# A graph layer whose VectorE passes over two SBUF operands are split into pieces

### What does this kernel compute?

```python
h = jnp.maximum(_layernorm(x), 0.0)
msg = jax.nn.relu(h[src] + edge_attr)
aggr = jax.ops.segment_sum(msg, dst, num_segments=N)
z = h + aggr
z = jax.nn.relu(z @ W1 + b1) @ W2 + b2
return x + (h + jax.nn.relu(z))
```

### What does the change do?

Each two-operand pass over SBUF becomes several instructions over 1, 2 or 5 rows of 96 a partition; the last piece carries the semaphore. The row factors of the normalisation are copied to PSUM first, and the two passes that apply them read them there. The sum `xk + hk` (L855), one instruction before, is spread over the ends of three groups.

```diff
+    ADD = 2
+    PIECES = 5
...
+        rstd_ps = const_ps[:, 256:256 + TK]
+        shift_ps = const_ps[:, 320:320 + TK]
+        e_rstd_ps = const_ps[:, 384:384 + EG]
+        e_shift_ps = const_ps[:, 392:392 + EG]
...
-            def scale_rows(out_rows, in_rows, rstd, shift, done):
-
-                then(nc.vector.tensor_tensor(out_rows, in_rows, rstd.unsqueeze(2).broadcast_to(in_rows.shape),
+            def scale_rows(out_rows, in_rows, rstd, shift, rstd_ps, shift_ps, done):
+
+                nc.vector.tensor_copy(rstd_ps, rstd)
+                then(nc.vector.tensor_copy(shift_ps, shift))
+                then(nc.vector.tensor_tensor(out_rows, in_rows, rstd_ps.unsqueeze(2).broadcast_to(in_rows.shape),
                                              ALU.mult))
-                nc.vector.tensor_tensor(out_rows, out_rows, shift.unsqueeze(2).broadcast_to(in_rows.shape),
+                nc.vector.tensor_tensor(out_rows, out_rows, shift_ps.unsqueeze(2).broadcast_to(in_rows.shape),
                                         ALU.add).then_inc(done, 1)
...
-                    nc.vector.tensor_tensor(msg[s][:, :], msg[s][:, :], hsrc[s][:, :], ALU.add).then_inc(summed[s], 1)
+                    for j in range(0, EG, ADD):
+                        part = slice(j * D, (j + ADD) * D)
+                        added_up = nc.vector.tensor_tensor(msg[s][:, part], msg[s][:, part], hsrc[s][:, part],
+                                                           ALU.add)
+                    added_up.then_inc(summed[s], 1)
...
-                nc.vector.tensor_tensor(h_rest[:, 0:(k1 - k0) * D].rearrange("p (k d) -> p k d", d=D),
-                                        hk[:, k0 * D:k1 * D].rearrange("p (k d) -> p k d", d=D),
-                                        table[:, k0:k1, 0, :], ALU.subtract).then_inc(wave_rest, 1)
+                for k in range(k0, k1, PIECES):
+                    e = min(k + PIECES, k1)
+                    last = nc.vector.tensor_tensor(
+                        h_rest[:, (k - k0) * D:(e - k0) * D].rearrange("p (k d) -> p k d", d=D),
+                        hk[:, k * D:e * D].rearrange("p (k d) -> p k d", d=D), table[:, k:e, 0, :], ALU.subtract)
+                last.then_inc(wave_rest, 1)
...
-            nc.vector.tensor_tensor(xk[:, :], xk[:, :], hk[:, :], ALU.add).then_inc(xh_done, 1)
+                n = g - (NS + 1)
+                for k in range(n, TK, NS - 1):
+                    part = slice(k * D, (k + 1) * D)
+                    last = nc.vector.tensor_tensor(xk[:, part], xk[:, part], hk[:, part], ALU.add)
+            last.then_inc(xh_done, 1)
```

More of the change, by code:

```diff
@@ L691, in _ @@
                 rows = lambda v: v[:, cols.start * D:cols.stop * D].rearrange("p (k d) -> p k d", d=D)
-                scale_rows(rows(hk), rows(xk), rstd[:, cols], shift[:, cols], scaled)
+                dve.wait_ge(scale_ready, b + 1)
+                scale_rows(rows(hk), rows(xk), rstd[:, cols], shift[:, cols], rstd_ps[:, cols], shift_ps[:, cols],
+                           scaled)
             for k, (j0, j1) in enumerate(lists):
@@ L732, in row_moments @@
                 rows = hsrc[s][:, :].rearrange("p (j d) -> p j d", d=D)
-                scale_rows(rows, rows, e_rstd[s][:, :], e_shift[s][:, :], e_scaled[s])
+                dve.wait_ge(e_scale_done[s], 1)
+                if s:
+                    dve.wait_ge(e_scaled[s - 1], 1)
+                scale_rows(rows, rows, e_rstd[s][:, :], e_shift[s][:, :], e_rstd_ps, e_shift_ps, e_scaled[s])
             dve.wait_ge(consts, 5)
@@ L768, in group @@
                     dve.wait_ge(e_scaled[s], 1)
-                    nc.vector.scalar_tensor_tensor(msg[s][:, :], hsrc[s][:, :], 0.0, msg[s][:, :], ALU.max, ALU.add
-                                                   ).then_inc(summed[s], 1)
+                    for j in range(0, EG, ADD):
+                        part = slice(j * D, (j + ADD) * D)
+                        added_up = nc.vector.scalar_tensor_tensor(msg[s][:, part], hsrc[s][:, part], 0.0,
+                                                                  msg[s][:, part], ALU.max, ALU.add)
+                    added_up.then_inc(summed[s], 1)
                 elif last:
@@ L811, in low_part @@
                 k0, k1 = batches[b]
-                nc.vector.tensor_tensor(table[:, k0:k1, 2, :],
-                                        h_rest[:, 0:(k1 - k0) * D].rearrange("p (k d) -> p k d", d=D),
-                                        table[:, k0:k1, 1, :], ALU.subtract).then_inc(wave_lo, 1)
+                for k in range(k0, k1, PIECES):
+                    e = min(k + PIECES, k1)
+                    last = nc.vector.tensor_tensor(
+                        table[:, k:e, 2, :], h_rest[:, (k - k0) * D:(e - k0) * D].rearrange("p (k d) -> p k d", d=D),
+                        table[:, k:e, 1, :], ALU.subtract)
+                last.then_inc(wave_lo, 1)
             group(0, 0, FIRST)
```

### Where does the old version spend its time?

The page is one execution under the profiler, slowest core; times in us unless marked ns, Lnnn a source line. Parts: engine busy times, 40 slices in busy tenths (PEclk is TensorE's granted clock), DMA queues, the critical chain, the costliest instruction groups (busy, mean ns, idle before and its releaser), DMA issues.

```text
span 963.0 us, 19738 instructions
## 1 busy us (share of the span) xinstructions
PE 817.5 (85%) x6623; PEld 651.5 (68%) x6623; DVE 604.0 (63%) x883; ACT 420.8 (44%) x1108; POOL 722.2 (75%) x744
## 2 busy tenths in 40 slices
PE   0256989889989999889899999889989998999984
PEld 0135777767767777767777777767767776777773
DVE  6865856666666566656666665665675666656651
ACT  3885433443443344334434443443444344434432
POOL 6887877777777777777777777777777777777773
PEclk9966999999999999999999999999999999999995
DMA  8423574433433443343333333433433343343321
GB/s 214 133 65 94 182 199 99 99 80 97 101 83 96 101 101 84 95 100 96 82 101 98 94 90 94 101 84 93 101 84 94 100 101 87 92 101 100 85 69 33
DMA packets 91574, 96.38 MB, mean 100 GB/s; under 512 B 47084, under 2 KB 65902, under 8 KB 90917
## 3 DMA queue, kind: packets, MB, share of 16 engines
q1 hardware_dynamic: 67470, 58.48, 22.2%
q0 software_dynamic: 23488, 36.08, 17.1%
q10 hardware_dynamic: 598, 1.60, 0.7%
HBM read 88.87 MB, written 7.22 MB: 100 GB/s over the span
## 4 chain that ended last, share of the span: by engine, by line
POOL 68%; issue 24%; ACT 1%; PE 1%; DVE 1%; POOLq 1%; DMA 0%; SPq 0%; DVEq 0%
POOL hsrc L429 68%; ACT pick L523 0%; ACT sums L557 0%; POOLq L457 0%; DMA hsrc<-h_rows,idx 0%; PE tr_ps L997 0%; DMA idx<-src 0%; PE tr_ps L1033 0%; POOLq L100 0%; ACT pick L527 0%; DVE e_stats L726 0%; PE win_ps L986 0%; POOLq L460 0%; DVE msg L769 0%; DVE hsrc L667 0%
## 5 line engine op out<-in xcount | busy, mean ns | idle before, releaser
L429 POOL DMA_INDIRECT hsrc<-h_rows,idx x709 | 693.3, 978 | 216.1 <-issue 215.8
L1014 PE MATMUL row_ps<-table,choose 128*128 128x288 bf16 x4753 | 613.5, 290 | 26.1 <-DVE choose L750 25.8
L1014 PEld LDWEIGHTS row_ps<-table,choose 128*128 128x128 bf16 x4753 | 465.1, 99 | 157.3 <-DVE choose L750 26.8
L750 DVE TENSOR_TENSOR choose<-col_ids,const_ps 128x3200 bf16<-128x3200 bf16 x194 | 338.9, 1785 | 12.1 <-PE row_ps L1014 6.7
L532 ACT ACTIVATE msg<-msg 128x768 f32<-128x768 f32 x103 | 86.8, 843 | 506.3 <-DVE msg L784 505.1
L784 DVE TENSOR_TENSOR msg<-msg,hsrc 128x768 f32<-128x768 f32 x100 | 96.8, 968 | 290.1 <-DMA hsrc<-h_rows,idx 290.0
L986 PE MATMUL win_ps<-pick,msg 128*96 128x80 f32 x1660 | 169.6, 258 | 66.7 <-ACT msg L532 63.5
L523 ACT ACTIVATE pick<-node_id,less_rel 128x80 f32<-128x80 f32 x830 | 219.0, 346 | 0.0
L986 PEld LDWEIGHTS win_ps<-pick,msg 128*96 128x96 f32 x1660 | 158.1, 172 | 89.3 <-issue 85.8
L527 ACT ACTIVATE pick<-pick 128x640 f32<-128x640 f32 x104 | 76.5, 736 | 3.3
L761 DVE TENSOR_REDUCE hsrc<-row_ps 128x96 f32<-128x288 f32 x97 | 43.7, 451 | 0.0
(11 more groups left out here) (101 smaller groups left out, 146.4 us busy)
## 6 DMA issues: line engine op xcount, KB each, us to landing
msg<-edge_attr SPq DMA_DIRECT2D x103, 336.0 KB
hsrc<-h_rows,idx POOLq DMA_INDIRECT x709, 2.5
src_all<-src SPq DMA_DIRECT2D x97, 64.0 KB, 3.0
msg<-edge_attr SPq DMA_DIRECT2D x103, 48.0 KB
xh_rows<-xk SPq DMA_DIRECT2D x1, 2352.0 KB
xk<-xh_rows SPq DMA_DIRECT2D x1, 2304.0 KB
out<-hk SPq DMA_DIRECT2D x24, 96.0 KB
idx<-src SPq DMA_DIRECT2D x103, 3.5 KB
```

Of the source, the lines that this page charges most:

```text
L429: nc.gpsimd.indirect_dma_start(out=hsrc_s[:, j * D:(j + 1) * D], out_offset=None, in_=h_rows, in_offset=bass.IndirectOffsetOnAxis(ap=idx_s ...
L750: nc.vector.tensor_tensor(choose[:, k0:k1, :], col_ids[:, k0:k1, :], src_ps.unsqueeze(1).broadcast_to([P, k1 - k0, P]), ALU.is_equal).then ...
L1014: last = nc.tensor.matmul(row_ps[s % 2][:, 0:PARTS * D], choose[:, k, :], table[:, k, :, :].rearrange("p c d -> p (c d)"), start=(k == 0), ...
```

### What were the times without the change?

| what | value |
|---|---|
| time, median of 3 (range) | 963.78 us (962.38 to 966.0) |
| the profiled execution: its time, its span | 965.0 us, 963.0 us |
| granted TensorE clock, mean | 0.953 |
| busy: PE, DVE, ACT, POOL | 817.5, 604.0, 420.8, 722.2 us |
| chain that ended last: POOL, "issue" | 68%, 24% of the span |
| gathers of L429: min, median, max | 940, 944, 5976 ns, 709 of them |
| gathers of L440 | 24, 26.6 us in all |
| store of `h` (L357), issue to landing | 4.4 us |

### What did the forecast say?

The prediction took GpSimd's gathers, lengthened by VectorE passes of two SBUF operands, to bound the kernel. Sum: 963.8 - 11 (early part) - 5.5 (loop) + 0.5 (later store) = 948 us, 8 in 10 between 943 and 956 us.

### What happened to the run time?

Change in run time: -0.56%.

| | before | after |
|---|---|---|
| time, median (8 runs each) | 962.47 us (959.41 to 966.0) | 957.34 us (956.22 to 958.53) |
| the profiled execution: its time, its span | 965.0 us, 963.0 us | 956.9 us, 954.9 us |
| busy DVE, POOL | 604.0, 722.2 us | 626.5, 712.1 us |
| last gather starts | 949.7 us | 941.7 us |

The ratio is 0.9944 (95% interval 0.9924 to 0.9964): 5 us faster, where 16 us were forecast (963.8 to 948 us). The two profiled spans differ by 8.1 us, more than the medians, as the profiled execution of before was 2.5 us above its own median. The traces say where time went; how much it was on average is said by the medians.

A forecast was written before the change was run, and what follows sets the result against it.

The forecast's parts named there:

- The loop: Gathers behind 112 us: they lose 9.6 us; pieces of a quarter should leave a third, 5 to 6 us gained.
- The cost to VectorE: VectorE's message adds in pieces: some 0.15 us more an add, inside its idle time.
- The first 24 gathers: Start of the kernel, gathers from `x`: their lost 3.9 us come back hardly at all, because of the second store.
- a term of +0.5 us in the sum: Ahead of the first gather from `h`: copies to PSUM delay the second store by half a us or more.
- The early part: Gathers between 40 and 112 us: some 14.4 us lost, pieces should leave about 3 us, 11 us gained.

### Why was the prediction right in direction and wrong in size?

The main cause of the measured outcome: the message add of each group (128 x 768 f32, both operands in SBUF) went from one instruction of 0.96 us to four of 0.36 us, and a gather that meets it is held up by the rest of one piece. Over their undisturbed 944 ns, the gathers of the loop lost 8.5 us before and 2.9 us after in the profiled executions. With the adds alone in one piece again, and all the rest as changed, the kernel took 960.55 us, 0.9997 of the kernel before (0.998 to 1.0014); changed, it is at 0.9944 (0.9924 to 0.9964).

Point by point:

- That GpSimd's gathers bound the kernel, and that the passes of two SBUF operands hold them up: right. The Trainium skill, SBUF — State Buffer, section "Who interferes with whom", says that a VectorE instruction with two SBUF inputs contends with a GpSimd instruction that reads SBUF, and that the contention is an exclusive lock. This trace agrees, 5.98 us for a gather under a pass of 5.05 us. The same section infers that `tensor_tensor` leaves the making of DMA descriptors alone; here a gather that takes its rows from an index list in SBUF did stall under it, and the measurement decides.
- The loop, 5 to 6 us from pieces of a quarter: right, 5.6 us between the two traces. The cost to VectorE was forecast at 0.15 us an add and was 0.21 us, inside its idle time.
- The first 24 gathers, of whose 3.9 us hardly anything was to come back: nearly right. GpSimd ran into the store of `h`, as forecast, and waited 2.1 us there. But the copies to PSUM were to put the store off by half a us, a term of +0.5 us in the sum; it was issued 0.8 us earlier than before (34.13 against 34.92 us), and the first gather from `h` started 1.2 us earlier, 39.08 against 40.32 us.
- The early part, 11 us: wrong, and this is the step that failed. Some 3 us were to be left there of 14.4 us; the gathers lost 14.2 us ahead of group 12, against 15.4 us before. The step took it that, as a stalled gather went on between one pass and the next, a piece would hold a gather up for its own length only. Where the trace of before shows a gather go on between two passes, a wait of VectorE stands between them in the program; the pieces follow each other without one. A pass of the table in five pieces kept a gather at 3.13 us, and with a wait between the pieces and nothing else changed at that place one under it took 1.28 us.
- What the prediction did not look for: behind the first limit stood a second. GpSimd cannot start group 12 before its list of sources is in SBUF, and SyncE issues that load behind the store of x + h and the wait for it. In the changed kernel GpSimd arrives at 136.97 us, just as its list must come in (it was issued at 128.95 us, and in the four other traces where it stands behind that wait and GpSimd waited for it, it was ready 6.8 to 8.3 us after its issue). With waits between the early pieces and the sum in fewer pieces the gathers lost 11 us less, and GpSimd waited 11.7 us for that list: 958.47 us. With the list's load issued ahead of the wait as well, the kernel took 950.39 us. So the 11 us could not have come from VectorE's pieces alone, even had GpSimd been let in between them. The chain of waits of the kernel before did not show this, as GpSimd reached that point at 139.44 us, behind the list. SyncE's timeline of the kernel before, in the line under this list, did: the list of group 12 is issued at 126.67 us. With the same 6.8 to 8.3 us to come in, an estimate, it was ready at 133.5 to 135.0 us, so with the sum done as early as it was, GpSimd could have started group 12 only 4.4 to 5.9 us earlier, whatever its gathers gained ahead of it.

```profile
126.67 2.23 SPq L303 DMA_DIRECT2D idx<-src  x1
```

What stays open: why four pieces of an add let a gather in at the end of each, while a row of pieces of a table pass, or of the sum x + h, mostly keeps it out to its end. It is not the number of pieces (with the numbers exchanged, adds in eight pieces still let gathers in, and a table pass in four pieces kept one out for 3.63 us and let another in after one piece, 1.36 us) nor the register load that follows the adds (moved, nothing changed); both of these were single executions, which is enough for the lengths of the gathers but not for small differences of the time. A wait in the program that is fulfilled already can be enough: in the kernel before, a gather of 2.29 us at 71.60 us was let in when the table pass over it ended, though the add behind that pass began without a pause. Other places of the operands in SBUF, and the time since VectorE last stood still, weren't tried.

### What carries over to other kernels?

Where GpSimd's indirect DMAs set the pace, look for gathers over their median length and for the VectorE pass of two SBUF operands that ends just before they do. Cut such a pass into pieces or take one operand from PSUM, and look in the trace whether the gather is let in between the pieces; where it is not, a wait between them does it, at a price: with 49 such waits the sum ended 8.5 us later (120.2 against 111.7 us). Before adding up a gain on a queue, ask of every list, buffer and store that the queue waits for when it would be ready if the queue came earlier.

### What did the runs show of the hardware that was not expected?

- A gather needs the port only at its start. In the loops of the two kernels with whole adds it lost nothing where the add's record began 43 ns or less before its own, or later, and the rest of the add where it began 47 ns or more before (gathers of 0.94 and up to 1.73 us). Where the two began within some 40 ns of each other and the gather was not held up, the add was: its record grew from 0.96 to as much as 1.03 us. The lost time ends 0.13 us before the end of the add's record, and the gather's record ends 0.82 us after it.
- VectorE can keep GpSimd out for longer than one instruction: a gather that came in the fourth of sixteen pieces of 0.25 us took 3.27 us, held until the instruction behind them had ended as well.
- In adds of eight pieces, a gather that came in the seventh was let in only at the end of the eighth and lost 0.24 us at most; one that came in an earlier piece was let in at the end of that piece.
- More pieces are not always better: adds of 1.4 us in eight pieces reached most next gathers and cost 11.9 us in the loop, where four pieces of 1.16 us cost 2.9 us and one piece of 0.96 us 7.1 to 8.5 us.
